# Last layer of a graph network: more blocks without gathers, and messages summed as three bf16 parts

**Profile.** The page is one execution under the profiler, slowest core; times in us unless marked ns, Lnnn a source line. Parts: engine busy times, 40 slices in busy tenths (PEclk is TensorE's granted clock), DMA queues, the critical chain, the costliest instruction groups (busy, mean ns, idle before and its releaser), DMA issues.

```text
span 2496.2 us, 45976 instructions
## 1 busy us (share of the span) xinstructions
PE 2217.1 (89%) x14658; PEld 1340.1 (54%) x14658; DVE 1178.2 (47%) x3903; ACT 690.5 (28%) x1244; POOL 1652.1 (66%) x1687
## 2 busy tenths in 40 slices
PE   1479999999789999889999977899999989999988
PEld 0124444444344444444555445677777777777766
DVE  8867777777521111152233244444444444444443
ACT  5566666666340000040011024111111111111111
POOL 5776666666057777267666607777777777777775
PEclk9759999999899999999999987798999898998988
DMA  4368888888489998658878935344444444444442
GB/s 126 118 232 272 285 271 281 271 279 274 143 257 270 271 270 267 190 175 266 263 233 245 267 105 161 108 117 115 117 113 117 112 116 117 118 117 117 109 123 55
DMA packets 332203, 465.70 MB, mean 187 GB/s; under 512 B 35716, under 2 KB 281639, under 8 KB 325303
## 3 DMA queue, kind: packets, MB, share of 16 engines
q1 hardware_dynamic: 260776, 268.84, 36.9%
q0 software_dynamic: 63984, 131.14, 18.3%
q10 hardware_dynamic: 7200, 62.72, 6.5%
HBM read 378.93 MB, written 83.64 MB: 185 GB/s over the span
## 4 chain that ended last, share of the span: by engine, by line
PE 37%; POOL 29%; issue 13%; ACT 10%; DVE 6%; ACTq 2%; DMA 1%; DVEq 1%; POOLq 0%
POOL gath L746 29%; PE bank L1005 28%; ACT shared L814 10%; PE bank L981 2%; PE bank L965 2%; ACTq L814 2%; PE bank L1202 1%; PE bank L1094 1%; PE bank L1067 1%; PE bank L1203 1%; PE bank L1068 0%; PE bank L1016 0%; DVE dense_sum L1438 0%; ACTq L817 0%; DVE stats L1229 0%
## 5 line engine op out<-in xcount | busy, mean ns | idle before, releaser
L746 POOL DMA_INDIRECT gath<-table,src_sb x1593 | 1555.1, 976 | 656.6 <-issue 546.4
L1005 PE MATMUL bank<-region,parts 128*128 128x500 f16 x4116 | 972.0, 375 | 9.2 <-DVE dense_sum L1438 8.5
L1005 PEld LDWEIGHTS bank<-region,parts 128*128 128x128 bf16 x4116 | 362.8, 97 | 396.8 <-issue 17.9
L814 ACT CAST shared<-bank 128x490 f32 x600 | 373.2, 622 | 201.8 <-ACT shared L814 155.5
L1052 PE MATMUL bank<-shared,parts 128*128 128x384 bf16 x1890 | 353.7, 338 | 0.0
L1430 DVE TENSOR_TENSOR acc<-acc,bank 128x31 f32 (+1 forms) x548 | 106.0, 193 | 508.6 <-PE bank L965 366.6
L908 ACT ACTIVATE region<-region 128x384 f32<-128x384 f32 x260 | 135.8, 522 | 744.8 <-DVE region L1547 738.0
L1547 DVE TENSOR_TENSOR region<-bank,gath 128x384 f32<-128x384 f32 x260 | 144.6, 556 | 413.6 <-issue 219.4
L962 PE MATMUL bank<-onehot,region 128*128 128x31 f32 x1662 | 238.2, 282 | 77.2 <-DVE onehot L1420 39.7
L962 PEld LDWEIGHTS bank<-onehot,region 128*128 128x128 f32 x1662 | 241.0, 210 | 116.7 <-ACT region L908 98.1
L981 PE MATMUL bank<-region 128*128 128x490 bf16 x600 | 235.8, 401 | 51.5 <-ACT shared L814 35.6
(11 more groups left out here) (166 smaller groups left out, 1392.8 us busy)
## 6 DMA issues: line engine op xcount, KB each, us to landing
region<-counts SPq DMA_DIRECT2D x252, 625.0 KB
counts<-shared ACTq DMA_DIRECT2D x50, 1225.0 KB
region<-in_edge_T SPq DMA_DIRECT2D x138, 384.0 KB, 3.3
gath<-table,src_sb POOLq DMA_INDIRECT x1593
region<-counts SPq DMA_DIRECT2D x28, 500.0 KB
table<-parts SPq DMA_DIRECT2D x36, 384.0 KB, 2.6
shared<-in_src_row SPq DMA_DIRECT2D x17, 192.0 KB, 3.8
acc<-in_x SPq DMA_DIRECT2D x12, 256.0 KB, 5.3
```

Source lines behind the costliest of these rows:

```text
L746: pool.indirect_dma_start(out=(gath if l == 3 else gath_parts)[:, BT * place + j, :], out_offset=None, in_=table[l], in_offset=bass.Indire ...
L814: nc.scalar.copy(stage[:, g % 2, :, bass.ds(at, CW)], count_bank(t)).then_inc(counts_ready, 1)
L1005: mm = nc.tensor.matmul(sum_bank(ordinal).rearrange("p (b n) -> p b n", b=RG), parts[:, hi, a, :], ring[:, q, :, h * G:(h + 1) * G], start ...
```

**Timings so far.**

- time, median of three runs: 2496.96 us (2494.86 to 2497.3)
- the profiled execution: 2498.0 us, span 2496.2 us
- TensorE matmuls busy (PE): 2217.1 us (89%)
- GpSimd busy (POOL): 1652.1 us (66%)
- VectorE busy (DVE): 1178.2 us (47%)
- ScalarE busy (ACT): 690.5 us (28%)
- 2000 to 2100 us, in the last layer: PE, DVE, ACT, POOL busy: 93.47, 46.42, 16.33, 75.92 us
- granted TensorE clock in that stretch: 0.95
- the chain that ended last, from 1500 us on: gathers (L746) 71.8%, issue 23.3%

**Computes.**

```python
src, dst = (edge_index[0], edge_index[1])
msg_in = jnp.concatenate([nodes[src], edge_features], axis=1)
messages = jax.nn.silu(msg_in @ mw1 + mb1)
aggregated = jax.ops.segment_sum(messages, dst, num_segments=nodes.shape[0])
upd_in = jnp.concatenate([nodes, aggregated], axis=1)
updated = jax.nn.silu(upd_in @ uw1 + ub1) @ uw2 + ub2
return nodes + updated
```

**Patch.** The own blocks come every 12 blocks instead of every 15 (21 instead of 17), each made in nine portions instead of twelve. A message is no longer summed as one f32 matmul operand: its upper half is read as bf16, VectorE subtracts that (`message_rest`), then subtracts the upper half of the rest (`message_last`, written as bf16), and TensorE sums the three parts in nine bf16 matmuls per block instead of three f32 ones. The sum of a block comes one tick later, the addition to the totals three ticks after the block instead of two, and the place of a block in the ring `pre` is held until the block is summed.

```diff
+NLAST = 2
+SUM_LAG = 1
-ADD_LAG = 2
+ADD_LAG = 3
...
-OWN_FIRST, OWN_EVERY = 36, 15
+OWN_FIRST, OWN_EVERY = 36, 12
-OWN_TICKS = 12
+OWN_TICKS = 9
...
+        rest = pre.rearrange("p q (t d) -> p q t d", t=BT)
+        msg_high = region[:, 2 * EF + 2 * PRE:2 * EF + 4 * PRE].rearrange("p (q t d h) -> p q t d h", q=NPRE, t=BT, h=2)
+        rest_high = region[:, 2 * EF:2 * EF + 2 * PRE].rearrange("p (q t d h) -> p q t d h", q=NPRE, t=BT, h=2)
+        last = region[:, 2 * EF + 4 * PRE:2 * EF + 4 * PRE + NLAST * BT * D].rearrange("p (q t d) -> p q t d", q=NLAST, t=BT)
...
                     if l == 3:
-                        mm = nc.tensor.matmul(summed_in(l, n)[:, 0:W], msg[:, n % NPRE, j, :], onehot[:, n % HOTS, j, :], start=(j == 0), stop=(j == BT - 1))
+                        for a, part in enumerate([msg_high[:, n % NPRE, j, :, 1], rest_high[:, n % NPRE, j, :, 1], last[:, n % NLAST, j, :]]):
+                            mm = nc.tensor.matmul(summed_in(l, n)[:, 0:W], part, onehot_h[:, n % HOTS, j, :, 1],
+                                                  start=(j == 0 and a == 0), stop=(j == BT - 1 and a == 2))
...
-                        pe.wait_ge(msg_ready, n + 1)
-                        sum_block(3, n)
+                        if SUM_LAG <= n < NB + SUM_LAG:
+                            pe.wait_ge(message_split, 2 * (n - SUM_LAG + 1))
+                            sum_block(3, n - SUM_LAG)
...
+                def message_rest(n):
+
+                    dve.wait_ge(msg_ready, n + 1)
+                    nc.vector.tensor_tensor(rest[:, n % NPRE], msg[:, n % NPRE], msg_high[:, n % NPRE, :, :, 1], ALU.subtract).then_inc(message_split, 1)
+
+                def message_last(n):
+
+                    dve.wait_ge(message_split, 2 * n + 1)
+                    after(dve, block_summed, BLOCKS_BEFORE[3] + n - NLAST + 1 if n >= NLAST else 0)
+                    nc.vector.tensor_tensor(last[:, n % NLAST], rest[:, n % NPRE], rest_high[:, n % NPRE, :, :, 1], ALU.subtract).then_inc(message_split, 1)
+
                 def add_features(n):
...
-                    after(dve, msg_ready, POOLED[m - NPRE] + 1 if m >= NPRE else 0)
-                    nc.vector.tensor_tensor(pre[:, m % NPRE], edge_bank(n)[:, 0:BT * D],
+                    after(dve, block_summed, BLOCKS_BEFORE[3] + n - NPRE + 1 if n >= NPRE else 0)
+                    nc.vector.tensor_tensor(pre[:, n % NPRE], edge_bank(n)[:, 0:BT * D],
...
+                        if 1 <= n < NB + 1:
+                            message_rest(n - 1)
                         if n < NB and n not in OWN:
                             add_features(n)
                         if ADD_LAG <= n < NB + ADD_LAG:
                             add(n - ADD_LAG)
+                        if 1 <= n < NB + 1:
+                            message_last(n - 1)
```

More of the change, by code:

```diff
@@ L394, in gnn_kernel @@
         msg_ready = sem("msg_ready")
+        message_split = sem("message_split")
         own_src_in = sem("own_src_in")
@@ L414, in gnn_kernel @@
                 ["z_mm", "z_ready", "row_mm", "rows_ready", "z_added"]]
-        USED[1] = USED[1] + ["sums_done", "degree_ready", "inverse_ready", "small_ready"]
+        USED[1] = [n for n in USED[1] if n != "res_ready"] + ["sums_done", "degree_ready", "inverse_ready", "small_ready"]
         st = [{n: sem(f"n{k}_{n}") for n in names} for k, names in enumerate(USED)]
@@ L907, in _ @@
                         else:
-                            nc.scalar.activation(msg[:, n % NPRE], pre[:, m % NPRE].rearrange("p (t d) -> p t d", t=BT),
+                            nc.scalar.activation(msg[:, n % NPRE], pre[:, n % NPRE].rearrange("p (t d) -> p t d", t=BT),
                                                  ACT.Silu).then_inc(msg_ready, 1)
@@ L1165, in _ @@
                         edge_products(n)
-                    for n in range(NB):
+                    for n in range(NB + ROWS_AT):
                         if n + AHEAD < NB:
```

**Outcome.** New time over old: 1.0135, so slower.

The changed kernel takes 2529.76 us, the median of six runs (2525.2 to 2538.46); the kernel before took 2497.06 us beside it (2494.86 to 2497.69). The ratio is 1.0135, 95% interval 1.0117 to 1.0153: slower by 1.35%. The profiled execution has a span of 2531.5 us (2496.2 before).

The account below looks back on a forecast made before the run. The prediction took GpSimd's gathers in the last layer to bound the kernel: 2497 - 15 (fewer gathers) + 40 (lengthened gathers) = 2522 us. It predicted 2520 us, range 2478 to 2560 us, slower by over 0.2% at 0.56.

Parts of the forecast that it names:

- GpSimd's gathers set the end: Last layer, steady stretch: gathers and the idle time between them fill GpSimd, 1.257 us per gather, 3.77 us per block of three.
- Four gathered blocks fewer, -15 us: GpSimd, last layer: the change removes four gathered blocks, 12 gathers at 1.257 us, 15 us off the binding chain.
- The lengthening of the gathers: Last layer: added VectorE subtractions with both inputs in SBUF lengthen gathers they meet; taken as 40 us in all.
- The lower bound of that term: Early ticks showed about 0.12 us of gather lengthening for a pair of subtractions, giving 33 us in all.
- The rule read from one lengthened gather: First ticks: a gather started during subtraction L1503 took 1.34 us, its 0.40 us excess being what was left of L1503.
- TensorE was called about even: TensorE: four more own blocks add some 106 us; cheaper sums save 0.43 us per block, 120 us in 277 blocks.
- VectorE was put at 350 us more: VectorE: two more 384-wide subtractions per block and 196 more one-hots, some 350 us more, about 84% of the layer.
- The strongest way to the other side: Added subtractions mostly fall between gather starts, GpSimd keeps 3.77 us per block, end at 2483 us; faster by over 0.2%: 0.36.

**Why the prediction was right, and which of its terms were off.**

The kernel became slower by 1.35% (2497.06 to 2529.76 us), because the two subtractions that the split of a message needs have both inputs in SBUF, and each holds up a gather that starts while it runs, on the engine that sets the end. The number that shows it: with one input of the two moved to PSUM, at the same length and with VectorE as busy, the kernel took 2491.13 us, against 2518.74 us for the same order of operations with both in SBUF. The prediction was 2520 us, slower, and that mechanism was its reason.

- That GpSimd's gathers set the end held. Before and after, GpSimd goes from one gather to the next with a pause of at most 0.32 us through the whole last layer, 975.8 and 1011.0 us long.
- Four gathered blocks fewer, -15 us: held. The changed kernel issues twelve gathers fewer, at 1.245 us each. With the subtractions cut to three elements the kernel took 2490.18 us, 5 us less than the one before it (2494.99 us beside it); of the other 10 us, 8 are in gathers that were still lengthened (6.6 of them in seven that were held through rows of one-hot operations), and 2 stay open.
- The lengthening of the gathers, taken at 40 us between 33 us from the first ticks and 66 us from a random meeting, measured 52.7 us (the part of the gathers above 0.94 us went from 13.8 to 66.5 us). This term was 12.7 us too small, more than the 7.8 us between the sum's 2522 us and the 2529.76 us that came: against it stand a layer that began 2.8 us earlier in the profile after than in the one before, and a profiled execution 3.5 us above the median. Its two parts tell more than the total. The meeting that the prediction priced, a gather held to the end of a subtraction in which it started, cost 36.8 us in 158 gathers. The rest came from a form that it had no term for: fourteen gathers that started in a row of one-hot operations were held through the row and the subtraction behind it, 16.2 us. With the second subtraction moved ahead of the addition of the features the first part stayed (38.7 us), the second was gone, and the kernel took 2518.74 us.
- The lower bound of that term, 33 us from 0.12 us for a pair of subtractions in the first ticks, was a wrong reading: the gathers held by the 13 pairs there add up to 3.2 us, 0.25 us a pair, which would have given 68 us. That the 40 us chosen lies near the 36.8 us is in part luck.
- The rule read from one lengthened gather in the first ticks of the layer, that it is held until the VectorE operation ends and then runs its remaining 0.81 us, came true for 175 of the 176 gathers over 1.05 us. It is what the operation reads, not the load on VectorE: of 49 gathers that started inside the addition of the features (PSUM and SBUF, 0.55 us) none took over 0.947 us, while 110 inside the second subtraction averaged 1.19 us; and with one input in PSUM, 154 gathers that started inside the subtractions took at most 0.948 us. The Trainium skill, "SBUF — State Buffer", section "Who interferes with whom", says that a VectorE instruction with two SBUF inputs contends with a GpSimd instruction that reads SBUF, and one with at most one such input, outside the two-port modes, does not. By that rule the PSUM input frees the gathers, and the traces agree: 955 ns a gather against 1008 ns. Two SBUF inputs are not the only case in the traces, though: gathers that started inside an integer operation of 0.36 us with one SBUF input (the own blocks' keys) averaged 1.13 us in the kernel before (5 of them) and 1.09 us in the changed one (3).
- TensorE was called about even, +106 us for own blocks and -120 us for sums. The profile has -21 us in all (2217.1 to 2196.2 us). It did not matter which, as the gathers followed each other without a longer pause both before and after. With the sums alone changed it was 81% busy in the steady stretch, and the kernel took 2537.78 us.
- VectorE was put at 350 us more and 84% of the layer. It measured 290 us more (1178.2 to 1468.2 us) and 74%. The durations of its operations add up to 361 us more (1383.2 to 1744.6 us), so the work was counted rightly; the busy time is less because operations that follow each other overlap by some 0.08 us in the records. No term of the sum came from it.
- The strongest way to the other side, that the subtractions fall between the starts of gathers, did not happen: about a quarter of the gathers (176 of 718 from 1560 us on) took more than 1.05 us.

So the expected gain went nowhere useful: the split freed TensorE's time, which was not what bound. The own blocks alone, with the f32 sums left as they were, took 2490.27 us, no more than the changed kernel with its subtractions cut to three elements (2490.18 us). With the own blocks alone TensorE, 98.7% busy, had become what the end waited for. What the split could have bought is only the time by which TensorE ends behind GpSimd with the own blocks alone: the last gather ended 25.3 us ahead of the end there and 14.8 us before the change, so some 10 us by that difference, an estimate that no run made true.

**What to carry to other kernels.**

Where GpSimd issues indirect DMAs back to back and binds, price every VectorE operation that is added by its inputs, not only by its length: one with two SBUF inputs costs the gathers it meets the rest of its run, one of the same length with an input in PSUM cost them nothing here. Count also what stands directly behind and ahead of it in VectorE's order: a gather can be held through a whole row. Look at the duration of single gathers and at what VectorE does at their start, in a stretch where both already meet; a handful of such records gave the size of the effect to within a factor of two. And take time off an engine only after seeing that the chain of waits runs through it.

**What the runs showed of the hardware that was not expected.**

- A gather can be held across a whole row of VectorE operations. One started 0.28 us after the first of six back-to-back one-hot operations, each reading SBUF alone, followed at once by a subtraction, and took 2.09 us, until 0.82 us after the subtraction's end. Of the 166 gathers that began while a one-hot operation ran, fourteen were held like this, 16.2 us above 0.94 us together; the other 152 averaged 0.95 us. The kernel with the subtractions cut to three elements has such long holds too (seven gathers, 6.6 us). In the other five kernels no gather of the layer takes more than 1.47 us: there the second subtraction doesn't stand ahead of the one-hot operations, or the own blocks come in twelve portions and the rows are shorter, or there is no subtraction. What decides isn't shown. The Trainium skill, "SBUF — State Buffer", section "Who interferes with whom", says that a VectorE instruction in a two-port mode contends with GpSimd as well; no run here shows whether the one-hot operations run in such a mode.
- A subtraction of three elements per partition, with two SBUF inputs, still took 0.16 us against 0.55 us for 384 elements, but held no gather to its end: the time above 0.94 us was 21.8 us, of which the seven gathers held through a row of one-hot operations make 6.6 us, against 13.8 us in the kernel before.
- With the own blocks alone changed, TensorE's granted clock was 0.99 in the steady stretch (2.4 GHz nearly throughout) and its busy share 98.7%; in the kernel before the clock was 0.92, part of it at 1.2 GHz, at 93.8%. Some 5% of idle time went with a clock 7% lower, and with it filled the same matmul took 6% less (0.174 us against 0.186). The busy share alone doesn't tell the clock: with one input of the subtractions in PSUM it was 0.95 at 92.7% busy. The added 106 us of matmuls fitted almost, and the own blocks alone gained 0.24% where 2515 us had been expected.
